# Adding the low part of the values onto the same PSUM columns, and normalising from PSUM

## The diff under test

The products now make three matmuls per block of 128 queries and 128 keys: `p_hi` with high part and ones (65 columns), `p_hi` with the low part (64 columns), added onto the first 64 of the same columns, and `p_lo` with high part and ones (65 columns). The output of 4 x 65 columns lies in one PSUM bank in place of two. ScalarE no longer copies it; VectorE takes the reciprocal and the product straight from PSUM, as the first thing in the tick, and the sum of high and low is gone. `link` stands for an instruction that counts up VectorE's own semaphore, and the wait for it.

```diff
-        o_ps = ps[:, 4:6, :]
+        o_ps = ps[:, 4, 0:4 * (DH + 1)].rearrange("p (t v) -> p t v", v=DH + 1)
...
-        rden = sb("rden", [P, 2, 2])
-
-        o_raw = sb("o_raw", [P, 2, 2, VW])
-        oT = o_raw[:].rearrange("p b t v -> p (b t v)")[:, 0:BLK]
+        rden = sb("rden", [P, 4])
+        oT = sb("oT", [P, BLK])[:]
...
                     for t in range(4):
-                        at0 = (t % 2) * VW
                         w = slice(kt * BLK + t * P, kt * BLK + (t + 1) * P)
-                        pe.matmul(o_ps[:, t // 2, at0:at0 + VW], p_hi[:, p % RING, w], v_head[i][:, k, :],
-                                  start=(k == 0 and t % 2 == 0), stop=False, skip_group_check=True)
-                        last = pe.matmul(o_ps[:, t // 2, at0:at0 + DH + 1], p_lo[:, p % RING, w],
-                                         v_head[i][:, k, 0:DH + 1], start=False, stop=(k == NT - 1),
-                                         skip_group_check=True)
+                        out = o_ps[:, t, :]
+                        pe.matmul(out, p_hi[:, p % RING, w], v_head[i][:, k, 0:DH + 1],
+                                  start=(k == 0 and t == 0), stop=False, skip_group_check=True)
+                        pe.matmul(out[:, 0:DH], p_hi[:, p % RING, w], v_head[i][:, k, DH + 1:VW],
+                                  start=False, stop=False, skip_group_check=True)
+                        last = pe.matmul(out, p_lo[:, p % RING, w], v_head[i][:, k, 0:DH + 1],
+                                         start=False, stop=(k == NT - 1), skip_group_check=True)
...
                     if q % 8 == 0 and not (first and q == 0):
-                        pe.wait_ge(o_read, g * 8 + q // 8)
+                        pe.wait_ge(o_used, g * 8 + q // 8)
...
-                if q >= 0 and q % 8 == 7 and not (last and q >= PAIR):
-                    act.wait_ge(pv_done, g * PAIR + q + 1)
-                    act.wait_ge(o_used, g * 8 + q // 8 + 1)
-                    nc.scalar.activation(o_raw[:], o_ps[:, :, 0:2 * VW].rearrange("p b (t v) -> p b t v", v=VW),
-                                         ACT.Copy).then_inc(o_read, 1)
...
-            def o_sum(g, q):
-
-                dve.wait_ge(o_read, g * 8 + q // 8 + 1)
-                nc.vector.reciprocal(rden[:].unsqueeze(3), o_raw[:, :, :, DH:DH + 1]).then_inc(dve_step, 1)
-                nc.vector.tensor_tensor(o_raw[:, :, :, 0:DH], o_raw[:, :, :, 0:DH], o_raw[:, :, :, DH + 1:VW], ALU.add
-                                        ).then_inc(dve_step, 1)
-                steps["n"] += 2
-
-            def o_divide(q):
+            def o_divide(g, q):
                 qb, i = q // 8 % 4, q // HEAD % 2
-                dst = o_sb[:, 4 * qb:4 * qb + 4, i * DH:(i + 1) * DH].rearrange("p (b t) d -> p b t d", b=2)
-                step_wait(0)
-                nc.vector.tensor_tensor(dst, o_raw[:, :, :, 0:DH], rden[:].unsqueeze(3).broadcast_to([P, 2, 2, DH]),
-                                        ALU.mult).then_inc(o_used, 1)
+                dst = o_sb[:, 4 * qb:4 * qb + 4, i * DH:(i + 1) * DH]
+                dve.wait_ge(pv_done, g * PAIR + q + 1)
+                link(nc.vector.reciprocal(rden[:].unsqueeze(2), o_ps[:, :, DH:DH + 1]))
+                nc.vector.tensor_tensor(dst, o_ps[:, :, 0:DH], rden[:].unsqueeze(2).broadcast_to([P, 4, DH]), ALU.mult
+                                        ).then_inc(o_used, 1)
...
-                for k in range(3):
-                    if k < len(jobs):
-                        m = done + k if first else g * AUX_PAIR + done + k
-                        take(jobs[k], aux_bank(done + k), m, g * 2 + p // HEAD)
-                    if k == 0 and ends:
-                        o_sum(g, q)
-                    if k == 1 and ends:
-                        o_divide(q)
+                if ends:
+                    o_divide(g, q)
+                for k in range(len(jobs)):
+                    m = done + k if first else g * AUX_PAIR + done + k
+                    take(jobs[k], aux_bank(done + k), m, g * 2 + p // HEAD)
```

More of the change, by code:

```diff
@@ L250, in block_program @@
         lo_pool, lo_dve = sem("lo_pool"), sem("lo_dve")
-        pv_done, o_read, o_used = sem("pv_done"), sem("o_read"), sem("o_used")
+        pv_done, o_used = sem("pv_done"), sem("o_used")
         stored = sem("stored")
@@ L584, in side @@
                     if job[0] == "turn":
-                        pe.wait_ge(o_used, g * 8 + 6 + job[1])
+                        pe.wait_ge(o_used, g * 8 + 5 + job[1])
                     if job[0] == "out" and job[1] == 0:
@@ L712, in tick @@
                 c = g * PAIR + p
-                q = p - LAG
                 if not (last and p >= PAIR):
@@ L953, in low @@
                                         ).then_inc(lo_dve, 1)
-            dve.sem_inc(o_used)
-            def o_sum(g, q):
-                dve.wait_ge(o_read, g * 8 + q // 8 + 1)
-                nc.vector.reciprocal(rden[:].unsqueeze(3), o_raw[:, :, :, DH:DH + 1]).then_inc(dve_step, 1)
-                nc.vector.tensor_tensor(o_raw[:, :, :, 0:DH], o_raw[:, :, :, 0:DH], o_raw[:, :, :, DH + 1:VW], ALU.add
-                                        ).then_inc(dve_step, 1)
-                steps["n"] += 2
-            def o_divide(q):
-                qb, i = q // 8 % 4, q // HEAD % 2
-                dst = o_sb[:, 4 * qb:4 * qb + 4, i * DH:(i + 1) * DH].rearrange("p (b t) d -> p b t d", b=2)
-                step_wait(0)
-                nc.vector.tensor_tensor(dst, o_raw[:, :, :, 0:DH], rden[:].unsqueeze(3).broadcast_to([P, 2, 2, DH]),
-                                        ALU.mult).then_inc(o_used, 1)
+            def o_divide(g, q):
+                qb, i = q // 8 % 4, q // HEAD % 2
+                dst = o_sb[:, 4 * qb:4 * qb + 4, i * DH:(i + 1) * DH]
[3 more added lines that the diff above has]
+                                        ).then_inc(o_used, 1)
             def tick(g, p, last, first=False):
@@ L991, in _ @@
                 tick(0, p, False, first=True)
-            steps["per"] = 8 + 2 * 8 + 2 + 2
+            steps["per"] = 8 + 8 + 2 + 2
             with dve.Fori(0, NP - 1) as g:
```

## The program it belongs to

```python
def _L0_attn_b_ref(x, W_w, W_b, out_w, out_b):
    H, DH = (16, 64)
    qkv = x @ W_w.T + W_b
    Q, K, V = jnp.split(qkv, 3, axis=-1)
    q, k, v = map(split_heads, (Q, K, V))
    dots = jnp.einsum('bhik,bhjk->bhij', q, k) * DH ** (-0.5)
    attn = jax.nn.softmax(dots, axis=-1)
    out = jnp.einsum('bhij,bhjk->bhik', attn, v)
    out = out.transpose(0, 2, 1, 3).reshape(b, n, H * DH)
    return out @ out_w.T + out_b
```

## Where the time went without the edit

| engine | busy us (share) | instructions |
|---|---|---|
| TensorE matmul | 1447.6 (89%) | 12250 |
| TensorE weight load | 1081.7 (67%) | 12250 |
| VectorE | 1172.8 (72%) | 1651 |
| ScalarE | 1112.4 (69%) | 1260 |
| GpSimd | 1135.5 (70%) | 561 |

### Its profile

One profiled execution on the slowest core, in us unless ns is written; L12 is line 12 of the kernel. 1 busy time (PEld: TensorE's weight loads), 2 busy tenths in 40 slices (PEclk: granted clock), 3 DMA queues, 4 the chain that ended last, 5 costly groups with the idle time before them and its releaser, 6 DMA issues.

```text
span 1619.7 us, 33955 instructions
## 1 busy us (share of the span) xinstructions
PE 1447.6 (89%) x12250; PEld 1081.7 (67%) x12250; DVE 1172.8 (72%) x1651; ACT 1112.4 (69%) x1260; POOL 1135.5 (70%) x561
## 2 busy tenths in 40 slices
PE   6797989899999898998899898989998989989988
PEld 2453567677767676776677676767676767777745
DVE  5746977786868686877777777858686868776533
ACT  1244678676777777777777686767777777768954
POOL 2345578686867677877777786768777768778755
PEclk9899999999999999999999999999999999999989
DMA  3002030202020201102020202020202011010000
GB/s 88 1 1 54 1 82 2 68 1 72 1 68 1 71 2 34 35 22 51 2 68 1 71 2 68 1 71 1 68 1 65 8 27 42 21 48 16 2 0 26
DMA packets 25195, 51.33 MB, mean 32 GB/s; under 512 B 6832, under 2 KB 13232, under 8 KB 25008
## 3 DMA queue, kind: packets, MB, share of 16 engines
q1 hardware_dynamic: 22640, 47.56, 11.5%
q10 hardware_dynamic: 2368, 1.32, 0.3%
HBM read 5.67 MB, written 1.05 MB: 4 GB/s over the span
## 4 chain that ended last, share of the span: by engine, by line
PE 62%; DVE 14%; issue 10%; DMA 6%; ACT 4%; POOL 2%; SPq 1%; DVEq 0%; ACTq 0%; POOLq 0%
PE ps L503 15%; PE ps L530 10%; PE ps L517 10%; PE ps L518 10%; PE ps L532 5%; DVE maxes L919 4%; DMA k<-k 3%; ACT p L721 3%; DMA k<-q 2%; DVE o_sb L969 2%; PE ps L404 2%; PE ps L406 2%; PE ps L405 2%; PE ps L510 2%; DVE wkq_hi L891 1%
## 5 line engine op out<-in xcount | busy, mean ns | idle before, releaser
L1069 POOL TENSOR_TENSOR p_lo<-p,p_hi 128x1024 f16<-128x1024 f32 x472 | 1017.0, 2165 | 335.8 <-ACT p_hi L730 333.7
L919 DVE TENSOR_REDUCE maxes<-ps 128x1 f32<-128x512 f32 x1024 | 698.1, 690 | 154.9 <-PE ps L503 153.5
L721 ACT ACTIVATE p<-ps 128x1024 f32<-128x1024 f32 x512 | 533.4, 1042 | 338.5 <-PE ps L518 338.4
L730 ACT ACTIVATE p_hi<-ps 128x1024 f16<-128x1024 f32 x512 | 531.8, 1039 | 0.0
L503 PE MATMUL ps<-k,q 128*128 128x512 f32 x1024 | 436.0, 430 | 83.6 <-DVE maxes L919 49.4
L530 PEld LDWEIGHTS ps<-v_head,p_hi 128*128 128x128 f16 x4096 | 362.7, 98 | 133.1 <-issue 117.8
L530 PE MATMUL ps<-v_head,p_hi 128*128 128x129 f16 x4096 | 436.9, 223 | 4.7 <-POOL p_lo L1069 2.3
L517 PE MATMUL ps<-q,k 128*128 128x512 f32 x1024 | 426.5, 416 | 2.6 <-ACT p L709 1.9
L532 PE MATMUL ps<-v_head,p_lo 128*128 128x65 f16 x4096 | 418.3, 194 | 0.0
L518 PE MATMUL ps<-q,k 128*128 128x512 f32 x1024 | 407.5, 398 | 0.0
L532 PEld LDWEIGHTS ps<-v_head,p_lo 128*128 128x128 f16 x4096 | 367.8, 99 | 8.5 <-issue 8.0
(11 more groups left out here) (128 smaller groups left out, 1004.4 us busy)
## 6 DMA issues: line engine op xcount, KB each, us to landing
q<-k SPq DMA_DIRECT2D x64, 256.0 KB, 3.8
v_head<-v_all SPq DMA_DIRECT2D x16, 516.0 KB, 3.4
k<-k SPq DMA_DIRECT2D x32, 256.0 KB, 4.5
k<-q SPq DMA_DIRECT2D x32, 256.0 KB, 3.0
xT_sb<-in_xT SPq DMA_DIRECT2D x4, 256.0 KB, 7.0
wkq<-in_wkq SPq DMA_DIRECT2D x16, 64.0 KB, 2.3
out_xT<-xT_sb SPq DMA_DIRECT2D x4, 256.0 KB, 2.4
v_all<-in_wgu SPq DMA_DIRECT2D x2, 384.0 KB, 5.9
```

What stands on the lines that cost most here:

```text
L721: nc.scalar.activation(p32[:, p % RING, :], src, ACT.Exp, scale=DH ** -0.5)
L730: nc.scalar.activation(p_hi[:, p % RING, :], src, ACT.Exp, scale=DH ** -0.5).then_inc(hi_done, 1)
L919: ins = nc.vector.tensor_reduce(maxes[:, t, kb:kb + 1], src, AX, ALU.max).then_inc(aux_used, 1)
L1069: nc.gpsimd.tensor_tensor(p_lo[:, p % RING, :], p32[:, p % RING, :], p_hi[:, p % RING, :], ALU.subtract).then_inc(lo_pool, 1)
```

## A guess before measuring

TensorE was taken to set the pace in most of the attention loop, with VectorE's normalising slowing one tick in eight. The terms summed as 1625 - 54 - 17 + 12 = 1566 us, range 1535 to 1612.

## Timing with the edit

Faster: a run takes 4.5% less time than it did.

The kernel takes 1552.55 us after the change (median of four runs, 1544.15 to 1555.59) beside 1625.72 us before (median of four runs): a ratio of 0.9549 with a 95% interval of 0.9515 to 0.9583. The profiled executions have spans of 1553.1 and 1619.7 us, so they show 66.6 us of the 73.2.

What follows compares the result with a forecast made beforehand.

Steps and rivals of the forecast that it cites:

- An end among the maxima costs 1.85 us beyond its ticks: VectorE's normalising in the attention loop: about 30 of 64 ends lie among maxima, saving 30 x 1.8 = 54 us.
- The other 34 ends gain half a microsecond each: Ends not among the maxima: perhaps 0.5 us saved at each by ScalarE's missing copy, 17 us.
- TensorE pays 12 us for the third product: TensorE's products with v: one more matmul and weight load, 88 against 85 ns a block; 4096 blocks add 12 us.
- The danger that a weight load could not follow the last faster than the mean of 43 ns: Rival on TensorE: three loads take 128 ns a block, 175 us more, about 1730 us; chance of slower 0.14.

## Looking back

### Why the prediction was right, and which of its terms were mis-sized

An end is a tick in which VectorE normalises a finished output. Of the 64 ends 30 lie among the maxima of scores that VectorE takes for the next head; the 270 other ticks of those stretches hold no end and are called regular here. "Spans" are those of the profiled executions, 1619.7 us before the change and 1553.1 us after.

The main cause of the gain is that the normalising product no longer reads both operands from SBUF. With both there it waited for GpSimd's running subtraction: before the change it took 0.41 to 2.27 us, 2.17 us at an end among the maxima, and with one operand in PSUM it takes 0.42 us in all 64 cases. The product of each kernel, with its durations in ns as minimum, median and maximum, before and then after:

```profile
L969 DVE TENSOR_TENSOR o_sb<-o_raw,rden x64: 410/922/2272, 233.4 to 1561.3; 128x256 f32<-128x256 f32 x64
L953 DVE TENSOR_TENSOR o_sb<-ps,rden x64: 424/424/426, 232.5 to 1499.7; 128x256 f32<-128x256 f32 x64
```

GpSimd's timeline before the change, beside the product that started at 772.28 us and took 2.17 us:

```profile
772.03 4.41 POOL L1069 TENSOR_TENSOR p_lo<-p,p_hi 128x1024 f16<-128x1024 f32 x2 [0.80 <-ACT p_hi L730]
```

The first of these two subtractions ended at 774.17, and the product 0.28 us later. It is so throughout the trace: the 25 old products that started while GpSimd was idle took 0.42 to 0.43 us, and the 39 that started beneath a GpSimd instruction ended 0.28 or 0.36 us after it. After the change 63 of the 64 started beneath one, and none waited.

When the copy and the division from SBUF were put back, with the new products kept, the kernel took 1606.9 us in place of 1552.6, and 44 us of the difference in the spans lay in the 30 ends among the maxima. An unused product of the same size with both operands in SBUF, added to the changed kernel just ahead of the real one, brought it to 1602.7 us; with one operand in PSUM, to 1561.8 us. So the product's new place in the tick does not by itself keep it out of GpSimd's way.

The Trainium skill, page "SBUF — State Buffer", section "Who interferes with whom", says that a VectorE instruction with two SBUF inputs contends with a GpSimd instruction that reads SBUF; its section "Summary: rules for kernel authors" adds that the second one to issue is blocked until the first finishes. The traces agree: with the division from SBUF put back, a product that started 0.16 us behind a GpSimd subtraction of 2.14 us took 2.26 us, and in the changed kernel one that read PSUM ran its 0.42 us beneath a subtraction of 2.14 us.

Step by step:

- An end among the maxima costs 1.85 us beyond its ticks, and the change takes nearly all of it, 30 x 1.8 = 54 us. Right: the 30 ticks fell from 128.3 to 77.5 us, which is 1.69 each and 50.8 in all. An end now costs about 0.13 us beyond a regular tick (2.58 against 2.45 us); VectorE's slack in a tick, 0.33 us before and 0.37 us after, hides most of the 0.60 us that its reciprocal and product take.
- The other 34 ends gain half a microsecond each by ScalarE's missing copy, 17 us. This is the term that was mis-sized by the most, and its reason was largely wrong. The parts of the run outside these ends and outside the regular ticks gained 30.2 us (change of heads 21.1, last head 2.1, the stretch behind the last tick 7.0). The copy is the smaller part: put back as extra work, it brought the kernel from 1552.6 to 1561.2 us, which is 9 us, or 6 us in the spans (1553.1 to 1559.1), or 16 us when each is set against the kernel before in its own round (ratios 0.9549 and 0.9646). By TensorE's waits the largest item is another: VectorE's split of the next head's weights, which reads SBUF alone and had been caught by GpSimd in the same way, as the next rows show.
- TensorE pays 12 us for the third product, some 3 ns per block. Right in its sign and too small: a block takes some 5 ns more (92 against 86 to 87, where the prediction had 88 against 85), and with the split of the product alone the kernel took 1641.0 us in place of 1619.6, 21.4 us more. That the 270 regular ticks of the changed kernel grew by only 13.9 us, near the 12, is no proof of the term, since the rest of the price lies in the other parts and is set off there against their gain.
- The danger that a weight load could not follow the last faster than the mean of 43 ns. It did not come: three loads fit into the 92 ns of a block, 31 ns each. The Trainium skill, page "TensorE: Matmul & The Clock Gate", section "Back-to-back issue gap", gives N/2.4 + 2.5 ns for an isolated matmul at full clock, an estimate of 29.6 ns for 65 columns; the trace shows 31. The same section of the Trainium skill gives a sustained figure of about 81 ns for 128 columns with a weight load each; here 129 columns, each with a weight load, took some 58 ns, and the measurement decides.

The sum was 1566 us, the measured time 1552.6. The three terms add up to a gain of 59 us, and the spans show 66.6: the second term was 13.2 us too small, the first 3.2 too large and the price of the regular ticks 1.9 too small. So two errors in part offset the largest one. The rest of the 13 us is mostly the difference between the gain in the medians, 73.2 us, and that in the spans.

At the change of heads before, VectorE's timeline shows the split of the next head's weights:

```profile
798.52 2.05 DVE L952 TENSOR_TENSOR p_lo<-p,p_hi 128x1024 f16<-128x1024 f32 x1 [1.99 <-ACT p_hi L730]
800.49 2.15 DVE L891 CAST wkq_hi<-wkq 128x128 fp32r<-128x128 f32 x1
802.67 2.11 DVE L892 TENSOR_TENSOR wkq_lo<-wkq,wkq_hi 128x128 fp32r<-128x128 f32 x1
```

with two subtractions of GpSimd back to back from 800.30 on:

```profile
800.30 4.33 POOL L1069 TENSOR_TENSOR p_lo<-p,p_hi 128x1024 f16<-128x1024 f32 x2 [0.82 <-ACT p_hi L730]
```

At the same place after the change the split is all but done when GpSimd next starts, at 775.59:

```profile
775.07 0.21 DVE L884 CAST wkq_hi<-wkq 128x128 fp32r<-128x128 f32 x1
775.31 0.29 DVE L885 TENSOR_TENSOR wkq_lo<-wkq,wkq_hi 128x128 fp32r<-128x128 f32 x1
```

TensorE waited 27.3 us for this split before the change, 12.4 us with the sums added in PSUM but ScalarE's copy and the division from SBUF kept, and not among its larger waits after. The change does not touch the split itself; it shifts where GpSimd stands when the split comes up. The gain by the split hangs on the timing of two engines, which the prediction did not look at, so that part of the gain is luck; and some of it was given back at once: the wait for the DMA that spreads the next head's q and k grew from 16.5 to 26.6 us. Which of the missing sum, the shorter copy and the faster product makes the shift was not separated. TensorE's transposes also waited 13.2 us for the normalised output before the change and 0.7 us after, while its next output's first product came to wait 6.9 us for it.

The last 7 us lie behind the last tick. One row of the table of stretches from each kernel, with TensorE's busy time first and the granted clock behind the engines; before:

```profile
1553.69:1570.00 16.31, 8.89 (x71) 5.13 (x68) 4.17 (x5) 4.37 (x7) 11.12 (x5) 0.65 0.00 0
```

and after:

```profile
1494.11:1510.00 15.89, 11.36 (x112) 5.23 (x109) 4.12 (x7) 5.52 (x9) 11.08 (x5) 1.00 0.00 0
```

There the last sum and product took 1.22 and 1.42 us beside GpSimd's work on the next weights, and TensorE waited 3.49 us for the copy, the sum and the product. After, the last product takes 0.42 us, and TensorE waits 0.73 us. In the profile before, the clock had fallen from 2.4 to 1.2 GHz at 1558.6 us, ahead of that wait, and was 0.50 from there to 1572.2 us; after, it stays at 2.4 GHz. The other traces speak for the clock as the larger part of the 7 us: behind the last tick's start the two executions that held 2.4 GHz here took 59.0 us (the kernel after) and 59.4 us (with one more product that reads PSUM), the five in which the clock fell took 62.6 to 66.0 us, and the 62.6 us belong to the changed kernel with a copy on ScalarE added, whose last product takes its 0.42 us too. How often the clock holds in either kernel is not shown by one profile of each.

### What to carry to other kernels

Before a short VectorE operation is moved or shrunk, read its minimum and maximum beside GpSimd's timeline: the operation here, whose duration ran from 0.41 to 2.27 us at one size, was waiting inside its own row, and the cure was where its operands lie. It was worth some 20 us of TensorE's time to add the low part in PSUM, since that let VectorE read its operand there, out of GpSimd's way. Whether VectorE could have added the low part straight from PSUM, without the third matmul, was not tried. A gain at the ends shifts the phase of everything behind them, so a forecast of it should look at the other operations that read SBUF alone and lie on the path.

### What the runs showed of the hardware that was not expected

- The hold-up is not a slowdown: the product of 256 elements needs some 0.4 us, and at an end among the maxima it took 2.17 to 2.27 us, about the length of one whole GpSimd subtraction, and ended 0.28 us behind it. A cast of 128 elements with a single SBUF operand was caught in the same way (2.15 us in place of 0.21).
- A third weight load and matmul per block cost TensorE only some 5 ns, whether the product added onto columns just written or wrote to its own: regular ticks are at 2.45 us in both.
- One added product of 0.4 us per end, 64 of them, brought the changed kernel from 1552.6 to 1602.7 us when its operands lay in SBUF and to 1561.8 us when one lay in PSUM.
